# One interleaved statistics instruction for the layer norms of two tiles, in the last two stages of a graph network

**Profiler page.** One profiled execution on the slowest core, in us unless ns is written; L12 is line 12 of the kernel. 1 busy time (PEld: TensorE's weight loads), 2 busy tenths in 40 slices (PEclk: granted clock), 3 DMA queues, 4 the chain that ended last, 5 costly groups with the idle time before them and its releaser, 6 DMA issues. The chain is left out here.

```text
span 4230.7 us, 89278 instructions
## 1 busy us (share of the span) xinstructions
PE 3230.3 (76%) x17532; PEld 2573.2 (61%) x17532; DVE 3073.6 (73%) x10677; ACT 2563.0 (61%) x6036; POOL 2387.4 (56%) x2527
## 2 busy tenths in 40 slices
PE   4899954554999999799999677667598858840787
PEld 2699952222788888677777555455388835530565
DVE  7888854444565665688888699999877788830998
ACT  0577742222566666688888587878777736630576
POOL 0255537776334434588888755555365436656465
PEclk9999975555999999899999888887799979975899
DMA  2588842232444444899999433333344347753343
GB/s 73 157 236 236 236 133 90 93 94 80 146 160 159 165 164 161 257 319 318 318 316 319 149 99 100 99 99 100 95 132 125 108 122 230 232 162 95 110 137 110
DMA packets 334415, 691.09 MB, mean 163 GB/s; under 512 B 69671, under 2 KB 179426, under 8 KB 334265
## 3 DMA queue, kind: packets, MB, share of 16 engines
q1 hardware_dynamic: 266697, 524.97, 39.4%
q0 software_dynamic: 67568, 164.67, 12.8%
HBM read 356.09 MB, written 344.69 MB: 166 GB/s over the span
## 5 line engine op out<-in xcount | busy, mean ns | idle before, releaser
L1131 POOL TENSOR_TENSOR mlp_r_parts<-mlp_r,mlp_r_parts 128x500 fp32r<-128x500 f32 x200 | 254.0, 1270 | 405.3 <-ACT mlp_r_parts L1117 396.9
L1270 PE MATMUL nodes_xp<-w_self,nodes_x3T 128*125 128x256 f32 x1600 | 415.4, 389 | 43.6 <-DVE nodes_elu L1371 42.3
L825 PE MATMUL gram<-gin_both,gin_am 125*128 125x257 f32 x404 | 204.2, 660 | 203.8 <-DVE gin_both L808 203.8
L1270 PEld LDWEIGHTS nodes_xp<-w_self,nodes_x3T 128*125 128x125 f32 x1600 | 268.8, 188 | 106.9 <-ACT nodes_x3T L1311 38.7
L1156 DVE BATCH_NORM_STATS2 mlp_stats<-mlp_y 128x500 f32 (+1 forms) x200 | 136.2, 681 | 253.0 <-ACT mlp_y L1107 253.0
L1070 PE MATMUL mlp_y<-mlp_hT,mlp_w 128*128 128x500 f32 x1200 | 296.5, 396 | 1.6 <-DVE mlp_hT L1150 0.8
L825 PEld LDWEIGHTS gram<-gin_both,gin_am 125*128 125x128 f32 x404 | 117.2, 320 | 290.8 <-issue 272.2
L1070 PE MATMUL mlp_y<-mlp_r_parts,mlp_w 128*128 128x500 f32 x1200 | 287.3, 388 | 0.8 <-ACT mlp_y L1107 0.8
L583 PE MATMUL gram<-rank_xc 125*128 125x257 f32 (+1 forms) x1600 | 279.1, 328 | 0.0
L184 POOL DMA_INDIRECT by_src<-rank_recs,rank_place x100 | 98.0, 980 | 311.5 <-DVE rank_recs L523 311.1
L583 PEld LDWEIGHTS gram<-rank_xc 125*128 125x128 f32 x1600 | 249.3, 191 | 22.4
(11 more groups left out here) (456 smaller groups left out, 11173.0 us busy)
## 6 DMA issues: line engine op xcount, KB each, us to landing
B<-mlp_y SPq DMA_DIRECT2D x100, 500.0 KB
nodes_y<-B SPq DMA_DIRECT2D x100, 500.0 KB
B<-nodes_u SPq DMA_DIRECT2D x100, 462.0 KB
rank_xin<-x SPq DMA_DIRECT2D x100, 448.0 KB
B<-rank_xc SPq DMA_DIRECT2D x100, 448.0 KB
mlp_h<-B SPq DMA_DIRECT2D x100, 448.0 KB
nodes_x<-x SPq DMA_DIRECT2D x100, 448.0 KB
out<-nodes_out SPq DMA_DIRECT2D x100, 448.0 KB
```

The lines of the kernel that those rows point to most:

```text
L825: mm = pe.matmul(gram[:, m, 0:F + 1], am[:, s, 128 * m:128 * m + 128], both[:, s, 0:F + 1], start=False, stop=True, skip_group_check=True)
L1131: pool.tensor_tensor(rp[:, s, 1, m, :], r[:, s, m, :], rp[:, s, 0, m, :], ALU.subtract).then_inc(s_rp, 1)
L1270: pe.matmul(xp[:, b, j, :], x3T[:, s, k, P * j:P * j + P], w_self[:, k, 0:F], start=(k == 0), stop=False)
```

**Starting point.**

- median of 3 runs: 4242.39 us (4241.73 to 4248.06)
- the profiled execution: its time, its span: 4233.51 us, 4230.7 us
- busy share of the span: TensorE 76%, VectorE 73%, ScalarE 61%, GpSimd 56%
- second attention stage (about 3420 to 3780 us), VectorE before the residual add, L2247: 20.0 us idle for the loads of xd, 34 times; 5.4 us for ScalarE's norm, 5 times
- sync engine, 3500 to 3700 us: 1.5 us of waits in all
- last stage (about 3940 to 4220 us), VectorE, mean of one: L2496 elu 692 ns, L2458 messages 489 ns, L2470 add 484 ns, L2491 quotients 424 ns, L1001 variance plus epsilon 125 ns, L1002 negated mean 143 ns

**Task.**

```python
def _layernorm(x, axis=-1, eps=1e-05):
    m = jnp.mean(x, axis=axis, keepdims=True)
    v = jnp.var(x, axis=axis, keepdims=True)
    return (x - m) / jnp.sqrt(v + eps)
...
    x = _layernorm(x + _L2_gnn_ref(x, edge_attr_8, ..., src, dst), axis=-1)
    x = _layernorm(x + _L3_gnn_ref(x, edge_index, ...), axis=-1)

# the end of the third layer
    a = a / s[dst]
    out = jax.ops.segment_sum(v[src] * a[:, :, None], dst, num_segments=n)
    return out.reshape(n, FEAT) @ Wo.T

# the end of the fourth layer
    w = ex / denom[dst]
    msg = xp[src] * w[..., None]
    agg = jax.ops.segment_sum(msg, dst, num_segments=n)
    out = agg.reshape(n, H * C) + bias
    return jax.nn.elu(out)
```

**Patch.** The rows of tiles 2k and 2k+1 lie side by side, and one `bn_stats` reads them with the elements of the two in turn. The instruction keeps separate statistics for elements at even and at odd places, so its six results are count, mean and squared deviations for the one tile and then for the other. The aggregate is gone; the variance, the Ln and Exp, and the negated product of mean and reciprocal root (moved from ScalarE to VectorE) are done once for two tiles. In the attention stage the sum is written over the loaded rows of xd, so that the next load into them waits for the norm's output, and the norm and all behind it run three tiles later. In the last stage the norm runs two tiles later, and the rows in PSUM have eight slots of 256, two to a bank, in place of four.

```diff
+PAIR = 2
+
+def both_of(at, ring):
+    first = at.slot(ring) - at.slot(PAIR)
+    return slice(first, first + 2)
+
+def pairs_only(step):
+    return lambda at: step(at) if at.slot(PAIR) == 1 or at.is_lead else None
+
+def pair_moments(dve, rows, ring, s_rows, st, s_st, q, s_q, r, s_r, nm, s_nm, s_used):
+    @pairs_only
+    def stats(at):
+        dve.wait_ge(s_rows, at.count(1, 1))
+        wait(dve, s_nm, at.uses(PAIR, 1, 1 - RING // PAIR))
+        dve.bn_stats(st[:, both_of(at, RING), :].rearrange("p j n -> p (j n)"),
+                     rows[:, both_of(at, ring), :].rearrange("p j f -> p f j")).then_inc(s_st, 1)
+
+    @pairs_only
+    def variances(at):
+        p = both_of(at, RING)
+        dve.wait_ge(s_st, at.uses(PAIR, 1, 1))
+        wait(dve, s_r, at.uses(PAIR, 1, 1 - RING // PAIR))
+        dve.tensor_scalar(q[:, p, 0], st[:, p, 2], 1.0 / F, EPS, ALU.mult, ALU.add).then_inc(s_q, 1)
+
+    @pairs_only
+    def means(at):
+        p = both_of(at, RING)
+        dve.wait_ge(s_r, at.uses(PAIR, 1, 1))
+        wait(dve, s_used, at.uses(PAIR, 2, 2 - RING))
+        dve.scalar_tensor_tensor(out=nm[:, p, 0], in0=r[:, p, 0], scalar=-1.0, in1=st[:, p, 1],
+                                 op0=ALU.mult, op1=ALU.mult).then_inc(s_nm, 1)
+    return stats, variances, means
+
+def pair_rsqrt(act, sem, at, s_q, q, lnq, r, s_r, s_nm):
+    p = both_of(at, RING)
+    act.wait_ge(s_q, at.uses(PAIR, 1, 1))
+    wait(act, s_nm, at.uses(PAIR, 1, 1 - RING // PAIR))
+    ch = Chain(act, sem, at.uses(PAIR, 2))
+    rsqrt(act, ch, r[:, p, :], lnq[:, p, :], q[:, p, :])
+    act.sem_inc(s_r, 1)
+
+def normed_row(act, at, s_nm, nm, r, rows, ring, out, kept, s_stored, landed, s_out):
+    s, o = at.slot(RING), at.slot(kept)
+    act.wait_ge(s_nm, at.uses(PAIR, 1, 1))
+    wait(act, s_stored[o], at.uses(kept, landed))
+    act.activation(out[:, o, :], rows[:, at.slot(ring), :], ACT.Identity, bias=nm[:, s, :], scale=r[:, s, :]).then_inc(s_out, 1)
...
@@ attention_sums @@
-    u, x3_all, x3T = ph.sb("u", [P, RING, F]), ph.sb("x3_xp", [128, LONG, F + FA]), ph.sb("x3T", [128, RING, KH, P])
+    u, x3_all, x3T = xd, ph.sb("x3_xp", [128, LONG, F + FA]), ph.sb("x3T", [128, RING, KH, P])
...
@@ SyncE @@
-                wait(sp, s_u, at.count(1, 1 - LONG))
+                wait(sp, s_x3, at.count(1, 1 - LONG))
...
-            run_stages(sp, [(14, keep), (4, load), (0, load_final)], T + 1, unroll=LONG, behind=LONG)
+            run_stages(sp, [(17, keep), (4, load), (0, load_final)], T + 1, unroll=LONG, behind=LONG)
...
-            run_unrolled(pool, [(0, put_final), (10, put)], T + 1, LONG)
+            run_unrolled(pool, [(0, put_final), (13, put)], T + 1, LONG)
...
-            run_stages(pe, [(0, carry_over), (1, turn), (9, product_x3), (7, turn_x3), (2, product)], T + 1, unroll=LONG, behind=LONG)
+            run_stages(pe, [(0, carry_over), (1, turn), (12, product_x3), (10, turn_x3), (2, product)], T + 1, unroll=LONG, behind=LONG)
...
-                normalise(act, ca, at, s_q, q, lnq, r, neg, nm, u, x3[:, :, 0:F], s_w, s_x3, LONG)
+                normed_row(act, at, s_nm, nm, r, u, LONG, x3[:, :, 0:F], LONG, s_w, 16, s_x3)
...
-            run_stages(act, [(0, copy), (7, copy_x3), (9, keep_xp), (5, norm)], T + 1, unroll=LONG, behind=LONG)
+            run_stages(act, [(0, copy), (10, copy_x3), (12, keep_xp), (5, rsqrts), (8, norm)], T + 1, unroll=LONG, behind=LONG)
...
-                wait(dve, s_x3, at.count(1, 1 - RING))
-                dve.tensor_tensor(u[:, s, :], op[:, b, 0:F], xd[:, at.slot(LONG), :], ALU.add).then_inc(s_u, 1)
-
-            stats, aggregate, last = row_moments(dve, u, s_u, st, s_st, mv, s_mv, q, neg, s_q, s_x3, s_hold)
-            run_stages(dve, [(0, sums.messages), (4, residual), (0, add), (5, stats), (0, sums.keep_lead), (0, denominators),
-                             (5, aggregate), (1, quotients), (0, reciprocals), (5, last)], T + 1, unroll=LONG, behind=LONG)
+                dve.tensor_tensor(u[:, at.slot(LONG), :], op[:, b, 0:F], xd[:, at.slot(LONG), :], ALU.add).then_inc(s_u, 1)
+
+            stats, variances, means = pair_moments(dve, u, LONG, s_u, st, s_st, q, s_q, r, s_r, nm, s_nm, s_x3)
+            run_stages(dve, [(0, sums.messages), (4, residual), (7, means), (0, add), (5, stats), (0, sums.keep_lead), (0, denominators),
+                             (1, quotients), (0, reciprocals), (5, variances)], T + 1, unroll=LONG, behind=LONG)
...
@@ self_sums @@
-    cps, tot, v = ph.ps("cps", [P, 512]), ph.ps("tot", [P, 2, 512]), ph.ps("v", [P, RING, 512])
+    cps, tot, v = ph.ps("cps", [P, 512]), ph.ps("tot", [P, 2, 512]), ph.ps("v", [P, 2 * RING, F])
...
-            run_unrolled(pool, [(0, own), (7, put)], T + 1)
+            run_unrolled(pool, [(0, own), (9, put)], T + 1)
...
-                wait(pe, s_out, at.count(1, 1 - RING))
+                wait(pe, s_out, at.uses(PAIR, 2, 2 - LONG))
...
-                normalise(act, ca, at, s_q, q, lnq, r, neg, nm, v[:, :, 0:F], out, s_w, s_out)
-            run_stages(act, [(0, picks), (6, norm), (3, exps)], T + 1)
+                normed_row(act, at, s_nm, nm, r, v, LONG, out, RING, s_w, 16, s_out)
+
+            @pairs_only
+            def rsqrts(at):
+                pair_rsqrt(act, ca, at, s_q, q, lnq, r, s_r, s_nm)
+            run_stages(act, [(0, picks), (6, rsqrts), (8, norm), (3, exps)], T + 1, unroll=LONG, behind=LONG)
...
-            stats, aggregate, last = row_moments(dve, v[:, :, 0:F], s_v, st, s_st, mv, s_mv, q, neg, s_q, s_out, s_hold)
-            run_stages(dve, [(0, messages), (4, elus), (0, add), (5, stats), (0, denominators), (5, aggregate), (1, quotients),
-                             (0, reciprocals), (5, last)], T + 1)
+            stats, variances, means = pair_moments(dve, v, LONG, s_v, st, s_st, q, s_q, r, s_r, nm, s_nm, s_out)
+            run_stages(dve, [(0, messages), (4, elus), (7, means), (0, add), (5, stats), (0, denominators), (1, quotients),
+                             (0, reciprocals), (5, variances)], T + 1, unroll=LONG, behind=LONG)
```

More of the change, by code:

```diff
@@ L2075, in attention_sums @@
     on, onT = ph.sb("on", [P, RING, F]), ph.sb("onT", [128, RING, KH, P])
-    u, x3_all, x3T = ph.sb("u", [P, RING, F]), ph.sb("x3_xp", [128, LONG, F + FA]), ph.sb("x3T", [128, RING, KH, P])
+    u, x3_all, x3T = xd, ph.sb("x3_xp", [128, LONG, F + FA]), ph.sb("x3T", [128, RING, KH, P])
     x3, s_blank = rows_of(x3_all), ph.sem("blank")
-    st, mv, neg, q, lnq, r, nm = (ph.sb(n, [P, RING, k]) for n, k in (("st", 6), ("mv", 2), ("neg", 1), ("q", 1), ("lnq", 1), ("r", 1), ("nm", 1)))
+    st, q, lnq, r, nm = (ph.sb(n, [P, RING, k]) for n, k in (("st", 3), ("q", 1), ("lnq", 1), ("r", 1), ("nm", 1)))
+    s_r, s_nm = ph.sem("r"), ph.sem("nm")
     tp, op, cps = ph.ps("tp", [128, 2, 4, 128]), ph.ps("op", [P, 2, 512]), ph.ps("cps", [P, 512])
@@ L2406, in residual @@
                 s, l = at.slot(RING), at.slot(LONG)
-                wait(pe, s_out, at.count(1, 1 - RING))
+                wait(pe, s_out, at.uses(PAIR, 2, 2 - LONG))
                 pe.wait_ge(s_l[l], at.uses(LONG, 32, 32))
-                pe.matmul(v[:, s, 0:F], ident, xd[:, l, 0:F], start=True, stop=False)
+                pe.matmul(v[:, l, 0:F], ident, xd[:, l, 0:F], start=True, stop=False)
                 pe.wait_ge(s_el, at.count(1, 1))
-                pe.matmul(v[:, s, 0:F], ident, ex[:, s, :], start=False, stop=True).then_inc(s_v, 1)
+                pe.matmul(v[:, l, 0:F], ident, ex[:, s, :], start=False, stop=True).then_inc(s_v, 1)
             run_stages(pe, [(0, leads), (0, totals), (4, residual)], T + 1, unroll=LONG, behind=LONG)
```

**After the run.** New time over old: 1.0062, so slower.

| | before | after |
|---|---|---|
| median of 5 runs | 4244.26 us (4241.73 to 4248.06) | 4269.28 us (4267.0 to 4270.73) |
| ratio | | 1.0062, 95% interval 1.0051 to 1.0072 |
| profiled execution: time, span | 4233.51, 4230.7 us | 4267.00, 4265.0 us |

The kernel became 25 us slower. The two profiled spans differ by 34 us, of which 9 had come up before the first changed stage, where the instructions are the same. The rest is found with the starts of four VectorE instructions: first and last quotient of the attention stage, the one that joins the gathered scores (self_top), first and last quotient of the last stage, and the span's end.

What follows compares the result with a forecast made beforehand. The prediction took the sync engine to bound the attention stage and VectorE the last stage, with TensorE the next floor. Sum: 4242.4 - 3 (drain) - 20 (last stage) = 4219 us, range 4206 to 4231 us.

Steps and rivals of the forecast that it cites:

- The steady state of the attention stage does not move, as the sync engine is full: Second attention stage: all six transfer issues per tile remain, 3.23 us per tile, so removing VectorE and ScalarE work changes nothing.
- The drain gains 3 us, as three pairs of stores no longer stand ahead of the last load: End of the attention stage: last xd load stands behind three fewer pairs of stores, about 1 us each: -3 us.
- The interleaved statistics take 0.69 us: Last stage: statistics of the interleaved 512 elements estimated at 0.69 us, saving 0.07 us per tile.
- The feared half rate: Interleaved read at half rate, 1.39 us per pair against 0.84, ending near 4252 us; slower by over 0.2%: 0.05.
- VectorE loses 0.26 us per tile in the last stage, -20 us: Last stage: VectorE falls to 2.33 us per tile; with 2.50 us expected per tile, 0.20 x 101 = -20 us.
- TensorE's 2.44 us per tile is the floor: Last stage: with VectorE at 2.33 us per tile, TensorE's 2.44 becomes the floor; 2.50 us expected as both wait.

**Why the prediction was wrong.**

**The main cause.** The change made the kernel 25 us slower because, in the second attention stage, it put VectorE and ScalarE into a loop. The negated product of mean and reciprocal root moved from ScalarE to VectorE, done seven tiles behind, as the third step of each of VectorE's iterations. Its input comes from Ln and Exp on ScalarE, which runs in order: they stand behind a copy that waits for TensorE's transpose of the quotients VectorE computed in the iteration just before, and behind three more copies. In the trace, the quotients start at 3601.53 us, the copies run from 3602.54, Ln and Exp from 3603.39, and VectorE, through with its residual add at 3602.75, stands until 3604.03: 1.28 us, and so at nearly every pair, 57 us over the stage. Some of it takes the place of the 42 us that VectorE had stood idle ahead of the residual add, of which 5 us were left; the stage, from its first to its last quotient, grew from 308.7 to 328.9 us. With that one operation a tile later and nothing else altered, the stage took 304.1 us and the kernel was level with the one before the change (1.0002). With the change left in the last stage alone it was level too (1.0009).

The forecast was 23 us faster and the kernel became 25 us slower. Of these 48 us, 20 lie in the attention stage, 18 in the last stage's gain that did not come, 7 in the drain (what is left of the attention stage behind its last quotient) and 3 at the end of the kernel.

**"The steady state of the attention stage does not move, as the sync engine is full": wrong in its conclusion.** This is the step that failed most, with its 20 us; without the attention part of the change the kernel was level with the one before. The reading of the kernel before was right: six issues took all of the sync engine's time (the 3.23 us per tile read off was that of one tile; over the stage it was 3.09), and with the product a tile later VectorE again waits for xd loads, 33.1 us, at much the same pace. What was left out is that the change also adds a wait on VectorE, for work that ScalarE can only do after VectorE's quotients of the iteration before. The sum counted operations that went away and never followed the new semaphore back to what stands ahead of it on the other engine. The load of xd waiting for the norm's output, 45.7 us on the sync engine, was not the cause: with the operation a tile later a wait of 20.5 us was still there and the stage had its pace back, and in the changed kernel VectorE waited for those loads only 1.8 us.

**"The drain gains 3 us, as three pairs of stores no longer stand ahead of the last load": wrong in sign.** Those stores do not vanish; they come behind it, and the stage ends only after them and GpSimd's scatters. From the last quotient to the end of the last issue of a store it took 17.9 us before and 22.4 us after, to the end of the last scatter 19.2 and 22.1 us, and the stretch to the next stage's work grew by 3.7 us, from 160.5. With the attention stage put back it was 160.3 us again, with the pairs in the attention stage 164 or 165 us in every kernel. That the lag of three more tiles makes it longer, and not another part of the change, is argued and not tested. The end of the kernel grew by 2.7 us as well, in every kernel with the paired norms of the last stage, probably because the norms, two tiles later, put off the last scatters. No term of the forecast stood for it.

**"The interleaved statistics take 0.69 us": right.** 0.693 and 0.685 us. The feared half rate did not come.

**"VectorE loses 0.26 us per tile in the last stage, -20 us": right in what it removes, wrong in what is left.** The stage gained 1.6 us; two operations had grown. The variance of two elements, counted as no longer than the one of one element, took 460 ns instead of 125, and nearly all of them ended with a scatter of GpSimd: taken as two operations of one element, 134 ns each, the stage was 9.4 us shorter. As it stood, variance and product took 31.2 us of VectorE in the stage, where the two small operations before had taken 27.1. The elu grew from 692 to 784 ns, 9.3 us in 101 tiles, since GpSimd's multiply now lay over it in 91 tiles instead of 68; these 9.3 us are busy time, and no run took away only the added overlap. With the product a tile later and the variance in two operations the kernel was 6.5 us faster than before the change (0.9982, 0.9972 to 0.9992): the last stage was 10.7 us shorter and the attention stage 1.9, and the two ends took 6.4 us of that back.

The page "SBUF — State Buffer" of the Trainium skill, section "Who interferes with whom", states that VectorE's tensor_scalar in a two-port mode contends with GpSimd for a shared pair of ports, that a VectorE operation with two SBUF inputs does so with a GpSimd one that reads SBUF, and that the one that issues first gets the ports while the other blocks. The trace agrees in the last stage: 0.53 us ending with the scatter, and 0.83 us for the elu against 0.42 us without the large multiply. In the attention stage the same operation of two elements mostly took 0.12 us beside a scatter. Where it began 0.28 us into one, the scatter took 1.11 us instead of 0.98: there GpSimd, which had started first, was the one that lost time, and the measurement departs from the rule. The page "VectorE: DVE Perf Modes" of the Trainium skill, section "Mode 2×_2P — use both read ports for one tensor", gives a tensor_scalar between SBUF tiles with an even outer dimension a two-port mode; the runs show only the durations.

**"TensorE's 2.44 us per tile is the floor": wrong.** That was busy time read off at VectorE's pace. With GpSimd's multiply cut to four elements per partition TensorE did the same matmuls in 2.18 us per tile and the stage took 218.0 us. What had held the last stage was VectorE, since the stage got shorter with its work, and 42 us of the stage, 0.42 us per tile, went with that multiply. The kernel before was not run with the small multiply; its elus were long in 55 of 77 tiles looked at.

**What to carry to other kernels.**

When an operation moves to another engine, write down for its new place what stands ahead of its producer in that engine's order; if it waits for the consumer's last iteration, one more tile of lag can be the whole repair, as it was here. Work that is put off does not leave the stage: here it came back in the drain, which grew. Before counting saved VectorE time, see which of its operations overlap GpSimd's: a gain can be eaten by operations that take longer beside it, and an engine's busy time read while another sets the pace is not its floor.

**What the runs showed of the hardware.**

- One statistics instruction over two tiles of 256 with the elements in turn takes 0.685 us from PSUM and 0.693 us from SBUF, against two of 0.42 us.
- In the last stage VectorE's variance on two elements per partition took up to 0.53 us beside a GpSimd scatter that it met 0.45 to 0.58 us after its start, and the one on one element never more than 0.154 us. Met at 0.28 us in the attention stage, the scatter took 1.11 us instead of 0.98 and the variance 0.12 us.
- With GpSimd's multiply of 256 elements per partition cut to 4, the last stage fell from 259.9 to 218.0 us, and VectorE's elu from up to 0.83 us to 0.42 us.
